# Router scores and mirrored rows from the raw input, with the norm applied afterwards

## The chip, the cores and the metric

The kernel runs on one core of a Trainium2 chip. The metric is the device time of one execution in microseconds, as the median of several runs. All stages run one after another on the same core; TensorE (PE), VectorE (DVE), ScalarE (ACT), GpSimd (POOL) and the queue engine SyncE (SP) work side by side within a stage.

## The reference, cut to what matters

The input x has 16 rows of 512 tokens with 128 features. Four layers follow each other, each on a layer norm of x and each added to x: a routed mirror layer ("attn_a"), a mixture of experts, an attention, and the mixture of experts again. Only the first and the routing into the second are touched. Of attn_a only this is left, since its second scatter overwrites the first:

```python
h = layernorm(x)
rw = einsum('bld,d->bl', h, router_w[0]) + router_b[0]
topk_value, topk_index = top_k(rw, 128)          # of 512 tokens
output = zeros_like(h)
output = output.at[barange, topk_index].set(h[barange, l - 1 - topk_index])
x = x + output
```

So each chosen token gets the normalised row of its mirror token (l - 1 - index) added, and every other token stays. The mixture of experts then normalises x, multiplies it by eight centroids, takes the largest, and runs two 128 x 512 matrices of that expert with a relu between.

## The kernel before

Tokens are held as 64 tiles of 128 tokens in `tiles[P, 64, 257]`: columns 128 to 255 are the raw row, 0 to 127 a normalised row, the last column a token number. Four tiles (TPB) make one of the 16 rows of x, and a quarter is 16 tiles.

The first stage is `setup()`, a block of engine programs that run side by side and wait for each other through semaphores. SP loads x in four quarters (L228), then the expert weights (L232 to L234). VectorE takes bn_stats of each quarter's tiles (L349), then a chain of 15 small steps (`norm_step`, L82 to L110) that gives `scale` and `bias` per token. ScalarE writes the normalised rows into columns 0 to 127 (L252). GpSimd multiplies eight tiles at a time by the router row (L294, `prod`), VectorE sums them to scores `rw` (L343) and adds the router's bias (L367). TensorE turns the scores (L314), VectorE finds the 128 largest of each row in 16 rounds of max and match_replace (L373, L374) and makes the mask `chosen` (L375, L377). Between the turning of the scores and that of the mask TensorE multiplies the normalised rows by a mirror matrix, four tiles to a PSUM bank (L322), and ScalarE copies the banks to `mirrored` (L258). TensorE's program is in order: the scores' transposes come ahead of the mirror matmuls.

The second stage is `route()`, again one block. GpSimd numbers the tokens with an iota (L604), multiplies the mirrored rows by the mask, eight tiles at a time (L610), and clears the pad rows (L412, L413); behind these come its 64 scatters (L619), one indirect transfer of a tile's 128 rows each, from `tiles` into the experts' sorted rows in memory. VectorE starts with a copy (L536); `statistics(r)` adds eight masked tiles (L543) and takes bn_stats (L547), `norms` runs the small steps, `sums` (L562) adds normalised rows, `place` finds expert and place. Two rounds of statistics and norms stand ahead of the loop, and the statistics of round r + 2 stand ahead of the placing of round r. ScalarE normalises (L508), TensorE turns rows and multiplies by the centroids (L484, L491). The scatters of round r wait for its nine placing steps and its sums. SP sends two large blocks of pad rows as soon as they are cleared (L471), and SP and ScalarE one per expert at the end (L420). The block ends when all scatters have landed.

Then `experts(0)`, `attention` and `experts(1)` run, each a block of its own.

Of the kernel before, what the change touches and what calls it, by code (L numbers as in the profile page):

```python
# [147 lines left out]
def build(nc, x, router_w, router_b, w_qkv, w_out, cent, ln_g, ln_b, w1, b1, w2, b2, rope, out):  # L148
# [11 lines left out]
    def ps(name, shape, dt=F32, to=ctx):  # L160
        return to.enter_context(nc.psum_tensor(name, shape, dt))
# [4 lines left out]
    with ctx:  # L166
# [24 lines left out]
        def setup():  # L191


            with ExitStack() as own:
# [14 lines left out]
                p_mir = [ps(f"p_mir{n}", [P, TPB, D], to=own) for n in range(2)]  # L209
# [10 lines left out]
                dv, scales_ready, h_ready = sem("a_dv"), sem("scales_ready"), sem("a_h_ready")  # L220

                with nc.Block() as block:
# [16 lines left out]
                    def _(act):  # L239
# [7 lines left out]
                        for q in range(4):  # L247
                            act.wait_ge(scales_ready, q + 1)
                            with act.Fori(2 * q, 2 * q + 2) as r:
                                for k in range(8):  # L250
                                    one = bass.ds(8 * r + k, 1)
                                    last = act.activation(tiles[:, one, 0:D], tiles[:, one, D:2 * D], ACT.Identity,  # L252
                                                          bias=bias[:, 0, one], scale=scale[:, 0, one])
                                last.then_inc(h_ready, 1)
                        with act.Fori(0, B // 2) as r:
                            for n in range(2):
                                act.wait_ge(mir_done, 2 * r + n + 1)
                                act.activation(mirrored[:, bass.ds(8 * r + 4 * n, 4), :], p_mir[n][:], ACT.Copy)\  # L258
                                   .then_inc(mir_free, 1)

                    @block.gpsimd
                    def _(pool):
# [26 lines left out]
                        def products(r):  # L289
                            for k in range(2):  # L290
                                hold(pool, h_ready, 2 * r + k + 1, passed)
                                if not (isinstance(r, int) and r == 0):
                                    hold(pool, score_done, 2 * r + k - 1, passed)
                                pool.tensor_tensor(prod[k][:], tiles[:, bass.ds(16 * r + 8 * k, 8), 0:D],  # L294
                                                   router[:, 0:D].unsqueeze(1).broadcast_to((P, 8, D)), ALU.mult)\
                                    .then_inc(prod_done, 1)

                        products(0)
                        with pool.Fori(1, NT // 16) as r:
                            products(r)  # L300

                    @block.tensor
                    def _(pe):
# [6 lines left out]

# [17 lines left out]
                        with pe.Fori(1, B // 2) as r:  # L328
                            mirror_rows(r)
# [1206 lines left out]
```

## Time and profile before

| | us |
|---|---|
| median of three runs (1564.83 to 1572.15) | 1564.96 |
| the profiled execution's own time | 1568.97 |
| its span, from first to last instruction | 1567.2 |
| setup, span time 0 to 85.6 | 85.6 |
| routing until the last scatter, 85.6 to 211.0 | 125.4 |
| last scatter to the experts' first load, 211.0 to 219.0 | 8.0 |
| the other stages, 219.0 to 1567.2 | 1348.2 |

Over the whole span PE is busy 80%, DVE 78%, ACT 65% and POOL 41%, but these are averages over stages with different limits. For a change in the first two stages the order of instructions there is what counts: which engine starts last, and what it waited for.

### The profile page before, as it was taken

How to read it: one execution, taken by the hardware profiler on the slowest of the kernel's cores; microseconds unless marked ns; L12 is line 12 of the kernel's file. 1: busy time of each engine (PE TensorE's matmuls, PEld its weight loads, DVE VectorE, ACT ScalarE, POOL GpSimd, SP SyncE). 2: the span in 40 equal slices, each digit the busy share in tenths (PEclk: the TensorE clock that was granted, in tenths of full speed). 3: DMA queues.
4: the chain of work that ended last, by engine and by line, in shares of the span. 5: the costliest groups of instructions: out<-in, count | busy, mean ns of one | idle time of the engine just before them, and what ended most of it. 6: DMA issues, size and time to landing. Idle time of an engine off the chain costs nothing. (4 is left out here: it accounts for less than half of the span.)

```text
span 1567.2 us, 37399 instructions
## 1 busy us (share of the span) xinstructions
PE 1246.7 (80%) x9119; PEld 666.0 (42%) x9120; DVE 1215.1 (78%) x3674; ACT 1023.4 (65%) x2323; POOL 637.4 (41%) x637
## 2 busy tenths in 40 slices
PE   0416439993589999999989989989999998828997
PEld 0415439993223333333323323333333332218997
DVE  7788526665699999999989989999999997145664
ACT  4418415551217888888878878878888887724654
POOL 2256735556134413524614614614633611043554
PEclk9955559996559999999999999999999999958998
DMA  7012323331000000000000000000000000023332
GB/s 229 0 54 73 126 80 97 103 103 47 13 1 15 16 2 16 29 16 16 29 17 17 29 17 16 29 18 15 29 23 2 22 23 16 8 68 92 103 102 68
DMA packets 59963, 69.67 MB, mean 44 GB/s; under 512 B 8939, under 2 KB 49188, under 8 KB 59812
## 3 DMA queue, kind: packets, MB, share of 16 engines
q1 hardware_dynamic: 47808, 40.50, 9.2%
q0 software_dynamic: 10752, 26.30, 5.0%
q8 instruction: 67, 1.10, 0.3%
q10 hardware_dynamic: 1252, 1.08, 0.3%
q14 instruction: 84, 0.69, 0.2%
HBM read 36.57 MB, written 30.49 MB: 43 GB/s over the span
## 5 line engine op out<-in xcount | busy, mean ns | idle before, releaser
L1097 DVE TENSOR_REDUCE neg<-p_max 128x1 f32<-128x512 f32 x1024 | 674.4, 678 | 74.2 <-PE p_max L1384 70.7
L1271 ACT ACTIVATE prob<-p_s 128x512 f32<-128x512 f32 x1024 | 582.1, 606 | 164.1 <-PE p_s L1345 154.7
L1384 PE MATMUL p_max<-k_t,q_t 64*128 64x512 bf16 x1024 | 344.6, 400 | 51.9 <-DVE neg L1097 38.7
L1345 PE MATMUL p_s<-q_t,k_t 64*128 64x512 bf16 x1024 | 356.2, 389 | 11.7 <-ACT prob L1271 10.7
L763 ACT ACTIVATE hid<-p_hid,pack 128x128 f32<-128x128 f32 x576 | 164.3, 368 | 187.9 <-PE p_hid L723 187.8
L1359 PE MATMUL p_o<-prob,val 128*32 128x512 f32 x2048 | 275.4, 609 | 9.5 <-ACT o_t L1277 6.4
L1384 PEld LDWEIGHTS p_max<-k_t,q_t 64*128 64x128 bf16 x1024 | 75.4, 94 | 352.9 <-DVE neg L1097 291.0
L1009 POOL COPY val<-qkv 128x512 f32<-128x512 f32 x16 | 10.1, 631 | 397.7 <-PE p_o L1359 384.8
L678 DVE COPY w_blk<-w_sb 128x512 f32 x144 | 61.6, 428 | 130.1 <-PE p_hid L723 85.8
L732 PE MATMUL p_res<-w_sb,hid 128*128 x1152 | 155.0, 278 | 2.9 <-issue 1.9
L723 PE MATMUL p_hid<-xn_t,w_blk 128*128 128x128 f32 x1152 | 155.6, 279 | 0.0
L723 PEld LDWEIGHTS p_hid<-xn_t,w_blk 128*128 128x128 f32 x1152 | 143.4, 196 | 0.5 <-issue 0.4
L732 PEld LDWEIGHTS p_res<-w_sb,hid 128*128 128x128 f32 x1152 | 140.5, 192 | 6.6 <-issue 5.4
L1345 PEld LDWEIGHTS p_s<-q_t,k_t 64*128 64x128 bf16 x1024 | 84.3, 93 | 90.7 <-ACT prob L1271 86.1
L772 POOL DMA_INDIRECT x<-res,x_ids x72 | 72.6, 1008 | 84.6 <-DVE res L690 77.9
L772 POOL DMA_INDIRECT out_dram<-res,x_ids x72 | 70.9, 985 | 87.4 <-DVE res L690 80.5
L1024 POOL DMA_INDIRECT sorted<-image,x_row x64 | 62.6, 978 | 95.6 <-DVE x_row L135 81.0
L1266 ACT ACTIVATE q_t<-p_b 128x512 bf16<-128x512 bf16 x128 | 78.8, 616 | 30.3 <-PE p_b L1371 30.3
L716 PE MATMUL p_xn<-ident,x_blk 128*128 128x128 f32 x144 | 40.6, 282 | 60.9 <-DMA x_blk<-sorted 60.9
L619 POOL DMA_INDIRECT sorted<-tiles,row_i x64 | 69.0, 1078 | 36.3 <-issue 34.4
L1359 PEld LDWEIGHTS p_o<-prob,val 128*32 128x32 f32 x2048 | 41.4, 108 | 82.1 <-issue 67.5
L1414 PE MATMUL p_b<-wt,hn_t 128*128 128x384 f32 x128 | 67.0, 609 | 4.6 <-ACT qkv L1227 2.9
(235 smaller groups left out, 1915.7 us busy)
## 6 DMA issues: line engine op xcount, KB each, us to landing
x_blk<-sorted SPq DMA_DIRECT2D x144, 128.5 KB, 2.0
xb<-x SPq DMA_DIRECT2D x16, 256.0 KB, 3.4
xr<-x SPq DMA_DIRECT2D x16, 256.0 KB, 3.1
q_t<-neg_t SPq DMA_DIRECT2D x192, 4.0 KB
sorted<-pads SPq DMA_DIRECT2D x2, 1028.0 KB, 7.0
w_sb<-in_L_ffn_W_dram SPq DMA_DIRECT2D x1, 2048.0 KB, 10.2
x<-res,x_ids POOLq DMA_INDIRECT x72, 2.3
out_dram<-res,x_ids POOLq DMA_INDIRECT x72, 2.3
```

Source lines behind the costliest of these rows:

```text
L619: pool.indirect_dma_start(rows, bass.IndirectOffsetOnAxis(row_i[:, i:i + 1], 0), tiles[:, i, :], None).then_inc(sent, 16)
L723: last = pe.matmul(p_hid[k % 2][:, c, :], w1_blk[:, k % 2, c * P:(c + 1) * P], xn_t[:, k % 2, :], start=True, stop=True)
L732: last = pe.matmul(p_res[k % 2][:, 0:D], hid[:, k % 2, c, :], w2_sb[:, bass.ds(e * FC + c, 1), :], start=(c == 0), stop=(c == FC - 1))
L763: last = act.activation(hid[:, k % 2, c, :], p_hid[k % 2][:, c, :], ACT.Relu, bias=b1_t[:, bass.ds(e * FC + c, 1)])
L772: pool.indirect_dma_start(dst, bass.IndirectOffsetOnAxis(ids[:, k % RING:k % RING + 1], 0), res[:, k % RING, :], None).then_inc(out_sent[k ...
L1097: dve.tensor_reduce(neg[:, j, 2 * g + a:2 * g + a + 1], max_bank(n)[:], AX.X, ALU.max, negate=True)\
L1266: act.activation(q_t[par][:, g, :], p_bb[:, 0:L], ACT.Copy).then_inc(query_ready, 1)
L1271: act.activation(prob[s % 2][:, k, :], p_s[k % 2][:], ACT.Exp, scale=SCALE)\
L1345: pe.matmul(p_s[k % 2][:], k_t[par][rows, h // 2, t * P:(t + 1) * P], q_t[par][rows, h // 2, :], start=True, stop=True).then_inc(s_done, 1)
L1359: last = pe.matmul(p_o[VW * j:VW * (j + 1), :], val[par][:, at:at + VW], prob[s % 2][:, j, :], start=(t == 0), stop=(t == TPB - 1))
L1384: pe.matmul(max_bank(n)[:], q_t[par][slot(a), g, j * P:(j + 1) * P], k_t[par][slot(a), g, :], start=True, stop=True).then_inc(max_done, 1)
L1414: pe.matmul(p_b[:, 0:3 * D], hn_t[:, j * P:(j + 1) * P], wt[:, 0:3 * D], start=True, stop=True).then_inc(qkv_done, 1)
```

## The change

The router's products and the mirror matmuls read the raw rows. For the scores, GpSimd multiplies raw rows, and VectorE applies the norm to the sums: rw = sum(x w) scale + bias sum(w) + router bias (three operations over all 64 columns). For the mirror rows, TensorE multiplies raw rows, ahead of the scores' transposes in its program, into four banks; TensorE also turns `scale` and `bias` with the mirror matrix, VectorE copies them to `turned`, and ScalarE applies them while it empties the banks, tile by tile. The norm chain runs over two halves of 32 tiles, not four quarters. In routing, GpSimd's masking is gone, so that its clearing of pad rows comes right behind its iota; VectorE's `statistics` uses, for each of the eight tiles, one scalar_tensor_tensor that multiplies by the mask and adds.

```diff
--- before.py
+++ after.py
@@ -206,7 +206,11 @@
...
 p_ch = ps("p_ch", [P, 512], to=own)
-p_mir = [ps(f"p_mir{n}", [P, TPB, D], to=own) for n in range(2)]
+p_st = ps("p_st", [P, 512], to=own)
+p_mir = [ps(f"p_mir{n}", [P, TPB, D], to=own) for n in range(4)]
+turned = sb("turned", [P, 2, NT], to=own)
+shift = sb("shift", [P, NT], to=own)
+w_sum = sb("w_sum", [P, 1], to=own)
 x_in = [sem(f"x_in{q}") for q in range(4)]
@@ -244,19 +249,16 @@
...
         act.dma_start(rrow[:, D:D + 1], router_b.rearrange("(a n) -> a n", a=1)).then_inc(small_in, 16)
-        for q in range(4):
-            act.wait_ge(scales_ready, q + 1)
-            with act.Fori(2 * q, 2 * q + 2) as r:
-                for k in range(8):
-                    one = bass.ds(8 * r + k, 1)
-                    last = act.activation(tiles[:, one, 0:D], tiles[:, one, D:2 * D], ACT.Identity,
-                                          bias=bias[:, 0, one], scale=scale[:, 0, one])
-                last.then_inc(h_ready, 1)
-        with act.Fori(0, B // 2) as r:
-            for n in range(2):
-                act.wait_ge(mir_done, 2 * r + n + 1)
-                act.activation(mirrored[:, bass.ds(8 * r + 4 * n, 4), :], p_mir[n][:], ACT.Copy)\
-                   .then_inc(mir_free, 1)
+        for half in range(2):
+            act.wait_ge(turned_ready, half + 1)
+            with act.Fori(2 * half, 2 * half + 2) as r:
+                for n in range(4):
+                    act.wait_ge(mir_done, 4 * r + n + 1)
+                    for j in range(TPB):
+                        one = bass.ds(16 * r + TPB * n + TPB - 1 - j, 1)
+                        last = act.activation(mirrored[:, bass.ds(16 * r + TPB * n + j, 1), :], p_mir[n][:, j, :],
+                                              ACT.Identity, bias=turned[:, 1, one], scale=turned[:, 0, one])
+                    last.then_inc(mir_free, 1)
     @block.gpsimd
@@ -286,18 +288,14 @@
         hold(pool, router_ready, 1, passed)
-        def products(r):
+        for q in range(4):
+            hold(pool, x_in[q], 16, passed)
             for k in range(2):
-                hold(pool, h_ready, 2 * r + k + 1, passed)
-                if not (isinstance(r, int) and r == 0):
-                    hold(pool, score_done, 2 * r + k - 1, passed)
-                pool.tensor_tensor(prod[k][:], tiles[:, bass.ds(16 * r + 8 * k, 8), 0:D],
+                if q:
+                    hold(pool, score_done, 2 * q + k - 1, passed)
+                pool.tensor_tensor(prod[k][:], tiles[:, 16 * q + 8 * k:16 * q + 8 * k + 8, D:2 * D],
                                    router[:, 0:D].unsqueeze(1).broadcast_to((P, 8, D)), ALU.mult)\
                     .then_inc(prod_done, 1)
-
-        products(0)
-        with pool.Fori(1, NT // 16) as r:
-            products(r)
     @block.tensor
@@ -307,26 +305,39 @@
...
           .then_inc(pack_done, 1)
+
+        def mirror_rows(r, quarter):
+            for n in range(4):
+                if quarter:
+                    pe.wait_ge(mir_free, 4 * r + n - 3)
+                for j in range(TPB):
+                    last = pe.matmul(p_mir[n][:, j, :], mirror[:],
+                                     tiles[:, bass.ds(16 * r + TPB * n + TPB - 1 - j, 1), D:2 * D],
+                                     start=True, stop=True)
+                last.then_inc(mir_done, 1)
+
+        def turn_scales(half):
+            pe.wait_ge(scales_ready, half + 1)
+            now = slice(32 * half, 32 * half + 32)
+            pe.matmul(p_st[:, 64 * half:64 * half + 32], mirror[:], scale[:, 0, now], start=True, stop=True)
+            pe.matmul(p_st[:, 64 * half + 32:64 * half + 64], mirror[:], bias[:, 0, now],
+                      start=True, stop=True).then_inc(turned_done, 1)
+
+        pe.wait_ge(x_in[0], 16)
+        mirror_rows(0, 0)
+        turn_scales(0)
+        pe.wait_ge(x_in[1], 16)
+        mirror_rows(1, 1)
+        turn_scales(1)
+        for q in (2, 3):
+            pe.wait_ge(x_in[q], 16)
+            mirror_rows(q, q)
         pe.wait_ge(rw_ready, 1)
...
         last.then_inc(rwT_done, 1)
-
-        def mirror_rows(r):
-            pe.wait_ge(h_ready, r + 1)
-            for n in range(2):
-                need(pe, mir_free, 2 * r + n - 1)
-                for j in range(TPB):
-                    last = pe.matmul(p_mir[n][:, j, :], mirror[:],
-                                     tiles[:, bass.ds(8 * r + 4 * n + TPB - 1 - j, 1), 0:D],
-                                     start=True, stop=True)
-                last.then_inc(mir_done, 1)
-
-        mirror_rows(0)
-        with pe.Fori(1, B // 2) as r:
-            mirror_rows(r)
         pe.wait_ge(chosen_ready, 1)
@@ -343,28 +354,38 @@
...
                    .then_inc(score_done, 1)
-        for q in range(4):
-            dve.wait_ge(x_in[q], 16)
-            for i in range(16 * q, 16 * q + 16):
-                last = dve.bn_stats(st[:, i, :], tiles[:, i, D:2 * D])
-            last.then_inc(stats_done, 1)
-            dve.wait_ge(stats_done, q + 1)
-            now = slice(16 * q, 16 * q + 16)
+        for half in range(2):
+            for q in (2 * half, 2 * half + 1):
+                dve.wait_ge(x_in[q], 16)
+                for i in range(16 * q, 16 * q + 16):
+                    last = dve.bn_stats(st[:, i, :], tiles[:, i, D:2 * D])
+                last.then_inc(stats_done, 1)
+                if q == 0:
+                    dve.wait_ge(pack_done, 2)
+                    dve.tensor_copy(pack[:], p_pack[:, 0:56])
+                    dve.tensor_copy(router[:], p_pack[:, 64:64 + D + 1]).then_inc(router_ready, 1)
+                if q == 2:
+                    reduce_scores(0)
+            dve.wait_ge(stats_done, 2 * half + 2)
+            now = slice(32 * half, 32 * half + 32)
             for i in range(NORM_STEPS):
...
             dve.sem_inc(scales_ready, 1)
-            if q == 0:
-                dve.wait_ge(pack_done, 2)
-                dve.tensor_copy(pack[:], p_pack[:, 0:56])
-                dve.tensor_copy(router[:], p_pack[:, 64:64 + D + 1]).then_inc(router_ready, 1)
-            else:
-                reduce_scores(q - 1)
-        reduce_scores(3)
+            if half == 0:
+                dve.wait_ge(router_ready, 1)
+                dve.tensor_reduce(w_sum[:], router[:, 0:D], AX.X, ALU.add).then_inc(sum_ready, 1)
+            dve.wait_ge(turned_done, half + 1)
+            dve.tensor_copy(turned[:, :, now], p_st[:, 64 * half:64 * half + 64]
+                            .rearrange("p (k n) -> p k n", k=2)).then_inc(turned_ready, 1)
+        for q in range(1, 4):
+            reduce_scores(q)
         dve.wait_ge(score_done, NT // 8)
-        dve.wait_ge(router_ready, 1)
-        dve.tensor_scalar(rw[:], rw[:], router[:, D:D + 1], None, ALU.add).then_inc(rw_ready, 1)
+        dve.wait_ge(sum_ready, 1)
+        dve.tensor_scalar(shift[:], bias[:, 0], w_sum[:], router[:, D:D + 1], ALU.mult, ALU.add)
+        o.run(dve.tensor_tensor(rw[:], rw[:], scale[:, 0], ALU.mult))
+        dve.tensor_tensor(rw[:], rw[:], shift[:], ALU.add).then_inc(rw_ready, 1)
         dve.wait_ge(rwT_done, 1)
@@ -376,6 +397,7 @@
...
         dve.wait_ge(chosen_in, 1)
+        dve.wait_ge(mir_free, B)
         dve.sem_inc(passed, 1)
         def table_memory(n, own):
@@ -537,11 +559,12 @@
         dve.wait_ge(dv, 1)
         def statistics(r):
-            eight = bass.ds(CH * r, CH)
-
-            dve.wait_ge(masked, r + 1)
-            dve.tensor_tensor(tiles[:, eight, D:2 * D], tiles[:, eight, D:2 * D],
-                              mirrored[:, eight, :], ALU.add).then_inc(x1_ready, 1)
+            for n in range(CH):
+                one = bass.ds(CH * r + n, 1)
+                last = dve.scalar_tensor_tensor(tiles[:, one, D:2 * D], mirrored[:, one, :],
+                                                chosen[:, n % TPB, bass.ds(2 * r + n // TPB, 1)],
+                                                tiles[:, one, D:2 * D], ALU.mult, ALU.add)
+            last.then_inc(x1_ready, 1)
             hold(dve, x1_ready, r + 1, passed)
@@ -604,11 +627,6 @@
...
             .then_inc(pad_ready, 1)
-        with pool.Fori(0, B // 2) as r:
-            two = mirrored[:, bass.ds(CH * r, CH), :].rearrange("p (b j) d -> p b j d", j=TPB)
-            picked = chosen[:, :, bass.ds(2 * r, 2)].rearrange("p j b -> p b j").unsqueeze(3)
-            pool.tensor_tensor(two, two, picked.broadcast_to((P, 2, TPB, D)), ALU.mult)\
-                .then_inc(masked, 1)
         fill_pads(pool, pads, pad_ready)
```

## Rows read from the trace of the kernel before

**Rows 1.** Busy time by stage: length, busy us (instructions) of PE, PEld, DVE, ACT, POOL.

```profile
0.00:57.20 57.20, 1.05 (x3) 0.68 (x4) 40.16 (x147) 27.74 (x67) 19.92 (x25) 1.00 0.54 157
...
85.60:122.70 37.10, 7.10 (x44) 6.21 (x44) 32.75 (x98) 11.90 (x31) 19.80 (x11) 0.50 0.18 57
122.70:211.00 88.30, 41.92 (x276) 38.36 (x276) 50.10 (x238) 45.91 (x115) 69.00 (x64) 0.50 0.31 106
211.00:219.00 8.00, 0.00 (x0) 0.00 (x0) 0.00 (x0) 0.00 (x0) 0.00 (x0) 0.50 0.05 16
```

**Rows 2.** Timeline of the setup: start us, duration us, engine, line, operation [idle before].

```profile
7.49 3.19 DVE L349 BATCH_NORM_STATS2 st<-tiles 128x6 f32<-128x128 f32 x16 [7.36 <-DMA tiles<-in_L_attn_a_x_dram]
...
13.92 0.18 DVE L110 SCALAR_TENSOR_TENSOR a_bias<-a_scale,a_mean 128x16 f32<-128x16 f32 x1
...
18.33 0.37 SPq L232 DMA_DIRECT2D b_sb<-in_L_ffn_b_dram  x1
...
19.11 2.21 POOL L294 TENSOR_TENSOR prod<-tiles,router 128x1024 f32<-128x1024 f32 x1 [15.73 <-ACT tiles L252]
19.32 2.04 DVE L107 SCALAR_TENSOR_TENSOR a_u<-a_t,a_scale 128x16 f32<-128x16 f32 x1
...
46.91 2.35 DVE L343 TENSOR_REDUCE rw<-prod 128x8 f32<-128x1024 f32 x2
...
57.23 0.25 DVE L367 TENSOR_SCALAR rw<-rw,router 128x64 f32<-128x64 f32 x1
```

**Rows 3.** Timeline of the start of routing.

```profile
85.82 0.25 POOL L604 IOTA tiles<- 128x64 int32 x1 [29.88 <-POOLq L222]
85.85 0.24 DVE L536 COPY taken<-region_e 128x8 f32<-128x8 f32 x1 [0.45 <-PEq L222]
86.13 15.99 POOL L610 TENSOR_TENSOR mirrored<-mirrored,chosen  x8
...
94.58 0.16 DVE L91 TENSOR_TENSOR r_t<-st 128x8 f32<-128x8 f32 x1
94.66 1.88 DVE L92 TENSOR_TENSOR r_v<-st 128x8 f32<-128x8 f32 x1
...
100.31 5.29 DVE L100 TENSOR_SCALAR r_w<-r_v 128x8 f32<-128x8 f32 x1
...
102.07 3.50 POOL L412 MEMSET pads<- 128x4096 f32 x1
...
107.83 1.22 DVE L543 TENSOR_TENSOR tiles<-tiles,mirrored 128x1024 f32<-128x1024 f32 x1
```

**Rows 4.** Timeline of the scatters: two of VectorE's additions, one long scatter, the last.

```profile
131.73 1.23 DVE L543 TENSOR_TENSOR tiles<-tiles,mirrored  x1 [0.64 <-issue]
...
131.99 1.81 POOL L619 DMA_INDIRECT sorted<-tiles,row_i  x1 [0.30 <-issue]
...
140.66 1.22 DVE L543 TENSOR_TENSOR tiles<-tiles,mirrored  x1 [0.60 <-issue]
...
209.98 0.97 POOL L619 DMA_INDIRECT sorted<-tiles,row_i  x1 [0.31 <-issue]
```

**Rows 5.** Timeline of the setup: ScalarE's eight normalisations, TensorE's transposes of the scores.

```profile
15.75 3.19 ACT L252 ACTIVATE tiles<-tiles,a_bias,a_scale  x8
...
57.54 1.03 PE L314 MATMUL p_rw<-ident,rw 128*16 128x128 f32 x4 [48.32 <-DVE rw L367]
```

**Rows 6.** Line of the mirror matmuls, 58 to 59 us: ns min/median/max, starts.

```profile
L322 PEld LDWEIGHTS p_mir<-tiles,mirror x4: 333/333/333, 58.2 to 58.8; 128*128 128x128 f32 x4
```

**Rows 7.** Timeline of the expert stage: a tensor_scalar with two pointers.

```profile
221.79 0.41 DVE L680 TENSOR_SCALAR xn_t<-p_xn,pack 128x128 f32<-128x128 f32 x1 [2.07 <-PE p_xn L716]
```

**Rows 8.** Timeline of the start of the attention stage: a clearing and VectorE beside it.

```profile
383.25 3.51 POOL L949 MEMSET stack<- 128x4096 bf16 x1
383.26 0.16 DVE L1072 SCALAR_TENSOR_TENSOR v_b<-t_b,v_b 128x4 f32<-128x4 f32 x1
383.46 3.33 DVE L1074 TENSOR_SCALAR v_b<-v_b 128x4 f32<-128x4 f32 x1
```

More of the change, by code:

```diff
@@ L219, in setup @@
                 stats_done = sem("a_stats_done")
-                dv, scales_ready, h_ready = sem("a_dv"), sem("scales_ready"), sem("a_h_ready")
+                dv, scales_ready, turned_done, turned_ready = sem("a_dv"), sem("scales_ready"), sem("turned_done"), sem("turned_ready")
+                sum_ready = sem("a_sum_ready")
                 with nc.Block() as block:
@@ L454, in s @@
                     return sem(f"{name}0")
-                masked, x1_ready, norm_done, place_step = s("masked"), s("x1_ready"), s("norm_done"), s("place_step")
+                x1_ready, norm_done, place_step = s("x1_ready"), s("norm_done"), s("place_step")
                 h_ready, xn_ready, sum_done = s("h_ready"), s("r_xn"), s("r_sum")
```

## The prediction

> **What bounds the kernel now.** I read the busy times by stage first [rows 1]. The change touches only what lies ahead of 219 us: the setup (0 to 85.6 us, its score part up to 57.2), the start of routing (85.6 to 122.7), the scatters (122.7 to 211.0) and a drain of 8.0 us in which no engine works. The expert and attention stages behind 219 us, to the end of the span at 1567.2, keep their code and their data, and the first of them starts when the scatters have landed; so what is won or lost ahead of 219 us should come out whole at the end.
>
> Then the order of instructions in each stretch. In the setup VectorE is the thread: bn_stats, then a chain of small norm steps, per quarter of the rows, and the sum of the scores [rows 2]. It doesn't run alone: a quarter's scores wait for ScalarE's normalised rows and then for GpSimd's products of 2.2 us each, and one norm step of 0.17 us stands 2.04 us because a product runs on GpSimd [rows 2]. bn_stats (3.19 us for 16) and the reduce (2.35 us for two) show no such stretch. From the finished scores at 57.48 us (57.23 + 0.25) to 85.6 it is the transposes and the top-128, which the change leaves alone.
>
> At the start of routing GpSimd multiplies the mirrored rows by the chosen mask, 8 operations in 15.99 us, and behind them clears the pad rows (3.50 us) [rows 3]. VectorE's norm steps for the first eight tiles crawl beside it: 1.88 us for L92, 5.29 us for L100, which waits through the last mask and the clearing. That chain, done without waits, would be over some 15 us earlier.
>
> From 122.7 us GpSimd is the bound: 64 scatters at 1.28 us (0.97 + 0.31) would be 81.9 us; they take 88.3 [rows 1, 4]. The rest is scatters that took longer, like the one of 1.81 us, which ends 0.84 us after VectorE's 1.22 us addition does [rows 4]. VectorE's eight tiles come round every 8.93 us there (131.73 to 140.66), GpSimd's eight scatters every 11 (8 x 1.28 and the stretch of one): VectorE has about 2 us to spare per round.
>
> **The change part by part: the setup.** ScalarE's 64 normalisations and their 2 us hand-overs leave the score path; GpSimd multiplies raw rows as soon as the router row is there. I walk VectorE's new order with the durations of [rows 2]. Quarter 0's bn_stats ends at 10.68; the two copies that stood behind the norms now come first, to 11.1. The rows of x arrive one quarter after another: the first lets bn_stats start at 7.49, the last lets SP go on at 18.33, so one every 3.6 us, the second at about 11.1. bn_stats to 14.3. GpSimd's first two products run from 11.3 to 15.7, so the norms for half 0 are held to 15.7; unheld they take 3.4 us for 16 columns (10.7 to 14.1), say 3.7 for 32: 19.4. Turning scale and bias on TensorE and copying them back is new: a group of four small transposes took 1.03 us [rows 5], so 1.0 us twice: 20.4. bn_stats 23.6, reduce of quarter 0 to 25.9, bn_stats 29.1 (GpSimd's next two products end at 29.3), norms 33.0, turning 34.0. From there products and reduces alternate: reduce 36.4, four products of 2.2 us from 35.3 to 44.0 with the reduces under them, the last reduce 45.2, three small operations 0.7: scores ready at 45.9 instead of 57.5, so 11.6 us earlier.
>
> One thing can be later: TensorE's transposes of the scores are queued behind all mirror matmuls. The last eight groups of four can start at 34.0 only, behind the second turning. When TensorE came out of idleness, the weight loads of the mirror matmuls took 333 ns each and came 0.2 us apart [rows 6]; with the matmuls a little slower than that, 0.21, eight records to a group (two to a tile) make 1.7 us, eight groups 13.6, and the end is 47.6. If matmuls are quicker, ScalarE paces them, at 0.40 us a tile (3.19 us for eight) [rows 5]: about 42. So nothing to 1.7 us; I take 0.6, and the setup is **11.0 us** shorter. ScalarE's 64 evictions (some 26 us at that pace) are over near 50, and so VectorE's new wait for them, with nothing but the block's end behind it, is met long before; the top-128, which runs to about 74, hides them, and without that cover they would cost the 4 us by which they outlast the scores.
>
> **The start of routing.** The eight masks (15.99 us) go. VectorE instead adds with eight scalar_tensor_tensor per eight tiles. No row shows one of 128x128. bn_stats on the same tile, 16 in 3.19 us, gives 0.2 us each, or 1.7 us for eight; the dearest near row, a tensor_scalar with two pointers that reads PSUM, 0.41 us [rows 7], gives 3.3 us. I take 1.8 us, near the bn_stats, as both stream 128 columns: 0.6 more than the 1.22 us addition it replaces.
>
> The clearing moves up to the front, behind an iota, and so beside VectorE's first instruction, a copy of 128x8. What waits for what is the question of this stretch. In the attention stage a scalar_tensor_tensor took its usual 0.16 us while a clearing ran, and the tensor_scalar behind it stood 3.33 us until it ended [rows 8]. So the additions run beside the clearing, but the copy ahead of them may not, and they wait for it. Before, the copy (0.24 us from 85.85) ended with the iota at 86.07 and the mask came after a small gap [rows 3]. Now the clearing follows the iota at once, as it followed the last mask at 102.07, and there L100, already waiting, was not let in between [rows 3]. I take the copy as held: additions start 3.9 us into the block (iota 0.25, clearing 3.5), take 1.8, bn_stats 1.7 with its hand-over, norms 3.4: 10.8 us from block start, where it was 107.83 - 85.82 = 22.0. That is 11.2 us; a copy let in would give 3.4 us more. Two more sets of additions, 0.6 each, stand ahead of the first scatter: **10.0 us** left (bounds 5.5 by the dear price, 13.7 with the copy let in and the cheap one).
>
> SP's transfers of pad rows wait for the clearing and move forward with it, into a stretch where nothing else is transferred and nobody waits for them.
>
> **The scatters.** Their number and their 1.28 us stay. One 1.22 us addition per round becomes eight of 0.2 us. A scatter seems to need VectorE's operation to end once, early: 131.99 to 133.80, the addition ending at 132.95 [rows 4]. About 0.8 us is lost so in each of five rounds, 4 us in all; behind a 0.2 us operation it would lose 0.2 at most, if GpSimd is let in between two that follow closely. It was when L92, issued right behind L91, still stood for the next mask (1.88 us) [rows 3]. Bounds: 4.0 won, or, if all eight hold on as one of 1.7 us, 0.5 more in five rounds, 2.5 lost. I take **2.5 us** won. VectorE's longer rounds, 8.93 + 0.6 and perhaps as much again for the addresses of eight instructions, stay under 11.
>
> The Trainium skill, "SBUF — State Buffer", section "Who interferes with whom", infers that writing the descriptors of GpSimd's transfers needs the write side of a port pair, of which a tensor_tensor takes the read side alone; by that the addition stretches no scatter, and the first of the two scatter rivals below holds. The row on the 1.81 us scatter disagrees.
>
> **Sum.** 11.0 + 10.0 + 2.5 = 23.5 us off the profiled execution's 1568.97 us (span 1567.2), 1545.5. That execution lies 4.0 us above the median of the runs, 1564.96; carried to the median it is 1541.5, which I forecast.
>
> **Rivals.** *The copy is let in* before the clearing: 3.4 us more, 1538. For it: the copy got through once, beside the iota; against: L100 did not. *The scatters keep their stretch*, because it doesn't come from the addition's length, or because eight additions hold on as one: the 2.5 us aren't won, or 2.5 are lost, 1544 to 1546.5; against it speaks the row on L92. *The setup gives less*, because mirror matmuls and evictions paced by one another keep TensorE from the score transposes: with 1.7 us late and the dear addition, 1547. *No change that can be told*, within 7.8 us (0.5%, about what a measurement of this kernel can tell from no change): the time ahead of 219 us would have to be given back behind it, or two thirds of the gain lost; nothing in [rows 1] shows a later event that is fixed in time. *Slower:* each of the eight additions waits for a scatter in progress, as L107 waited for a product [rows 2]. Then a round of VectorE is 8.93 - 1.22 + 8 x 1.28 = 17.9 us instead of 11 for GpSimd, 6.9 us in each of five rounds, 34 us lost against the 21 won ahead of the scatters: 1578. It decides from 0.9 us per addition, where five rounds lose the 21. Against it: the short VectorE steps between the scatters keep the 8.93 us round now, while a scatter is nearly always running.
>
> **How the numbers follow.** Copy held, 0.45; copy let in, 0.2; scatters keep their stretch, 0.17; setup and additions dearer, 0.1; within 0.5%, 0.05; slower, 0.03. The bounds of the terms add up to 13 and 29 us, and not all ends come together; 1535 to 1552 leaves out the last two cases and the far ends. Faster by over 0.5%: 0.92; within: 0.05; slower: 0.03.
>
> **What would show it.** Scores ready near 46 us and the score transposes at once behind; the setup's end near 74.6; VectorE's copy at the start of routing long (3.5 us) or short; eight additions in 1.8 us; the first scatter 21 us earlier than 122.7; the scatters from first to last in 86 us; experts starting near 196 us. The forecast is wrong if the additions cost over 0.4 us each, if a late mirror group holds the scores, or if later stages move by more than 2 us.

## The result and the profile after

The changed kernel takes 1553.64 us, the median of six runs (1549.0 to 1557.77), against 1564.89 before: ratio 0.9919, 95% interval 0.9896 to 0.9943. That is faster by 11.3 us (0.8%), not by the 23.5 forecast, and 1.6 us above the range. The profiled execution took 1551.55 us (span 1549.7), 2.1 us under its median; that of before lies 4.0 us over its own, so the spans differ by more than the medians do. Stages are compared below.

The busy times by stage, columns as in [rows 1]: scores, rest of the setup, start of routing, scatters, drain.

```profile
0.00:45.45 45.45, 22.18 (x140) 21.10 (x141) 31.38 (x117) 24.16 (x65) 19.76 (x25) 0.89 0.68 197
45.45:73.32 27.87, 1.22 (x8) 0.79 (x8) 24.93 (x52) 1.18 (x4) 0.00 (x1) 0.53 0.00 0
73.32:101.20 27.88, 7.10 (x44) 6.21 (x44) 25.76 (x119) 11.95 (x31) 3.76 (x3) 0.50 0.25 76
101.20:187.65 86.45, 41.95 (x276) 38.33 (x276) 55.74 (x273) 45.84 (x114) 67.25 (x64) 0.50 0.33 109
187.65:195.57 7.92, 0.00 (x0) 0.00 (x0) 0.00 (x0) 0.00 (x0) 0.01 (x1) 0.50 0.05 17
```

The timeline of the changed kernel: the end of the scores and the start of routing.

```profile
45.17 0.22 DVE L388 TENSOR_TENSOR rw<-rw,shift 128x64 f32<-128x64 f32 x1
45.45 0.61 PE L339 MATMUL p_rw<-ident,rw 128*16 128x128 f32 x4 [3.19 <-DVE rw L388]
...
73.32 0.24 POOL L627 IOTA tiles<- 128x64 int32 x1 [29.92 <-POOLq L227]
73.34 3.66 DVE L558 COPY taken<-region_e 128x8 f32<-128x8 f32 x1 [0.46 <-PEq L227]
73.44 3.54 POOL L434 MEMSET pads<- 128x4096 f32 x1
...
77.03 2.19 DVE L564 SCALAR_TENSOR_TENSOR tiles<-mirrored,chosen,tiles 128x128 f32<-128x128 f32 x8
79.37 1.64 DVE L570 BATCH_NORM_STATS2 st<-tiles 128x6 f32<-128x128 f32 x8
...
84.26 0.18 DVE L110 SCALAR_TENSOR_TENSOR r_bias<-r_scale,r_mean 128x16 f32<-128x16 f32 x1
...
101.20 1.17 POOL L637 DMA_INDIRECT sorted<-tiles,row_i  x1 [24.12 <-issue]
```

The scores are ready at 45.39 and TensorE turns them at once. The setup ends at 73.32 (85.82 in [rows 3]). VectorE's copy is held for as long as the clearing runs, 3.66 us. Then the eight additions take 2.19 us, and no norm step waits: bn_stats and the whole chain run from 79.37 to 84.44, where single steps stood 1.88 and 5.29 us in [rows 3]. The first scatter comes at 101.20.

The scatters of the changed kernel, and the first load of the experts.

```profile
111.37 2.47 DVE L564 SCALAR_TENSOR_TENSOR tiles<-mirrored,chosen,tiles  x8 [0.66 <-issue]
...
112.94 1.06 POOL L637 DMA_INDIRECT sorted<-tiles,row_i  x1 [0.31 <-issue]
...
115.55 1.28 DVE L585 TENSOR_TENSOR tiles<-tiles,h_f 128x512 f32 x2
115.58 2.12 POOL L637 DMA_INDIRECT sorted<-tiles,row_i  x1 [0.30 <-issue]
...
186.68 0.97 POOL L637 DMA_INDIRECT sorted<-tiles,row_i  x1 [0.30 <-issue]
...
195.57 0.37 SPq L685 DMA_DIRECT2D x_blk<-sorted  x1
```

From first to last 85.48 us (87.24 before: 209.98 - 122.74). The experts start at 195.57 instead of 219.00: **23.4 us** are won up to there, as forecast. By the medians about half of it is lost again, in a stage whose code nobody touched. In this pair of profiles the time behind the scatters is 5.9 us longer (1549.7 - 195.57 = 1354.1 against 1348.2): attention's rounds take 12.3 us more, the stretch ahead of them 4.0 less, and the other stages 2.4 less. The first run below shows that stretch to differ by as much between two executions of one kernel.

That stage is attention. Its loop over the 16 rows of x (`over_rows`) is unrolled for the first and the last rows, and TensorE has a real loop of two rows in between, with three jumps back. They fall into the rounds 6, 8 and 10, counted from 1 by SP's loads of `xr` and measured from one load to the next (called "rows" in the quoted expectations):

```
us per round       5     6     7     8     9    10    11
before          56.4  61.6  56.1  61.5  55.4  59.5  56.1
after           56.8  64.5  56.2  64.2  55.4  64.6  56.4
```

TensorE at the first jump, timeline of before, and its windows (after the five engines' busy times: granted clock, DMA).

```profile
810.88 0.38 PE L1384 MATMUL p_max<-k_t,q_t 64*128 64x512 bf16 x1 [3.26 <-issue]
...
806.00:810.00 4.00, 1.62 (x14) 0.62 (x14) 1.78 (x3) 1.22 (x3) 0.00 (x0) 1.00 0.04 10
810.00:814.00 4.00, 3.12 (x14) 0.49 (x16) 1.82 (x7) 1.47 (x3) 0.00 (x0) 0.66 0.03 6
814.00:818.00 4.00, 3.90 (x28) 1.07 (x28) 3.44 (x11) 3.40 (x8) 1.64 (x2) 0.92 0.00 0
```

The same of the changed kernel.

```profile
782.24 0.60 PE L1402 MATMUL p_max<-k_t,q_t 64*128 64x512 bf16 x1 [4.51 <-issue]
...
785.16 1.94 PE L1377 MATMUL p_o<-prob,val 128*32 128x512 f32 x8 [1.67 <-ACT prob L1289]
...
778.00:782.00 4.00, 0.00 (x0) 0.00 (x0) 0.00 (x0) 0.00 (x0) 0.00 (x0) 0.87 0.01 4
782.00:786.00 4.00, 2.09 (x9) 0.46 (x12) 1.74 (x7) 1.47 (x3) 0.00 (x0) 0.50 0.02 4
786.00:790.00 4.00, 4.00 (x28) 1.11 (x24) 2.03 (x7) 1.94 (x4) 0.61 (x1) 0.50 0.02 4
790.00:794.00 4.00, 4.00 (x28) 1.22 (x32) 3.21 (x8) 3.61 (x9) 3.04 (x4) 0.85 0.19 66
```

At the jump TensorE waits for nothing that the profile shows ("issue"): 3.26 us before, 4.51 after, with every engine idle in the window 778 to 782. After the longer stop the granted clock is 0.50 (1.2 of 2.4 GHz) for two windows, where before had 0.66 and 0.92, and a second stop follows, 1.67 us ahead of p_o, put down to ScalarE; the p_max matmul takes 0.60 us instead of 0.38. The instruction queue, which brings TensorE's program in packets of 16384 bytes, moved 67 packets before and 71 after (the page's part 3), and 4 at each of the first two jumps (in 16 us around them), where before had 2 and 3. The change made the mirror matmuls a straight run: 52 more of four instructions each, less 11 others, so 197 more of TensorE's instructions stand ahead of attention. 18255 instructions (9127 + 9128) in 71 packets are 257 to a packet, and 272 in the kernel before (9119 + 9120 in 67): a rough count, as waits and increments aren't among them and packets can be fetched twice.

### The profile page after: what moved, and what is told of

The parts are those of the page before. It is cut to its first block and busy times, and to the rows that moved or that the text cites. A ratio compares the mean times of both kernels' runs of the same rounds, so it can differ in the third digit from the quotient of the medians.

```text
span 1549.7 us, 37269 instructions
## 1 busy us (share of the span) xinstructions
PE 1251.6 (81%) x9127; PEld 669.9 (43%) x9128; DVE 1203.4 (78%) x3699; ACT 1011.8 (65%) x2307; POOL 619.7 (40%) x629
## 5 line engine op out<-in xcount | busy, mean ns | idle before, releaser
L1363 PE MATMUL p_s<-q_t,k_t 64*128 64x512 bf16 x1024 | 357.3, 390 | 11.6 <-ACT prob L1289 10.6
```

What stands on the lines that cost most here:

```text
L1363: pe.matmul(p_s[k % 2][:], k_t[par][rows, h // 2, t * P:(t + 1) * P], q_t[par][rows, h // 2, :], start=True, stop=True).then_inc(s_done, 1)
```

## The experiments

The theory to test is **placement** (P): the loop's own code is the same, but it begins elsewhere in a packet, each jump back waits longer, and the clock stays low for longer behind it. The rivals: the time is lost because attention now starts at another moment, or it is a matter of single executions. Idle instructions on TensorE (each adds to a semaphore that nobody waits for at that point) move the loop and, as long as TensorE has time for them, change nothing else.

**The changed kernel again**, no edit, as the measure of what executions differ by.

> The changed kernel once more, unchanged. Ahead of the experts the profiled execution of after is 23.4 us shorter (219.00 to 195.57 us), but the attention stage is about 8 us longer, most of it in the rows of attention that begin with a jump back of TensorE's loop (61.6, 61.6 and 59.5 us before; 64.5, 64.2 and 64.6 after). Theory P (placement): this is a property of the program and comes again: the same three rows again near 64.5 us, the time again near 1553. Theory R (it changes from run to run): the three rows lie anywhere between 59 and 65 us, and the time between 1545 and 1558.

1554.69 us, ratio 0.9922 (0.9905 to 0.9938); rounds 6, 8, 10: 64.3, 64.6, 65.0 us. The loss repeats. The experts started at 195.66. The stretch from attention's first load to round 1 was 110.1 us here and 105.7 in the first profile, and that from the last of these loads to the second experts 86.9 and 81.1: so much differs between executions of one kernel, and the argument rests on no such difference.

**Before, with the loop moved to where the change puts it.**

```diff
+                        for _ in range(197):
+                            pe.sem_inc(passed, 1)
                         pe.wait_ge(rw_ready, 1)
```

> The kernel before with 197 idle semaphore increments on TensorE in the setup, where it waits for the scores anyway (idle from 9 to 57 us). 197 is by how much the change makes TensorE's program longer ahead of attention (52 matmuls of four instructions, less 11 others). Theory P: the attention loop then lies where it lies in the changed kernel, each of the three rows with a jump back takes some 64.5 us instead of 60 to 61.5, and the kernel is about 10 us slower than before, 1575. Theory T (the attention stage is longer because it starts at another time or in another state of the engines): the same as before, 1565, and the three rows as before. Slower by the idle increments themselves: none, they are hidden.

1576.54 us, ratio 1.0060 (1.0040 to 1.0079): 10 us slower by idle instructions. The experts start at 218.98, as before. TensorE at the first jump:

```profile
806.65 0.60 PE L1386 MATMUL p_max<-k_t,q_t 64*128 64x512 bf16 x1 [4.54 <-issue]
...
806.00:810.00 4.00, 1.24 (x4) 0.23 (x4) 1.74 (x7) 1.47 (x3) 0.00 (x0) 0.50 0.03 8
810.00:814.00 4.00, 3.90 (x22) 1.23 (x24) 1.39 (x5) 1.35 (x3) 0.61 (x1) 0.50 0.01 4
```

The long stop and the halved clock are there, without the change: its edits are not needed for the loss, and neither is an earlier start of attention.

**After, with the loop moved back** (197 + 59 = 256).

```diff
                         last.then_inc(rwT_done, 1)
+                        for _ in range(59):
+                            pe.sem_inc(passed, 1)
```

> The changed kernel with 59 idle semaphore increments on TensorE after the scores' transposes, where it waits 26 us for the mask. With them its program is 256 instructions longer than before's ahead of attention, about one packet of its instruction queue (18255 instructions of TensorE to 71 packets of q8). Theory P: the loop lies in its packet as in the kernel before, the three rows go back to 60 to 61.5 us, and the kernel takes about 1543, as forecast from the stages ahead. Theory T: 1553.6, the three rows as in the changed kernel.

1542.97 us, ratio 0.9860 (0.9831 to 0.9889). The jump, and the windows around it:

```profile
784.58 0.38 PE L1404 MATMUL p_max<-k_t,q_t 64*128 64x512 bf16 x1 [2.76 <-issue]
...
782.00:786.00 4.00, 1.43 (x12) 0.36 (x12) 1.00 (x4) 0.79 (x2) 0.00 (x0) 1.00 0.04 10
786.00:790.00 4.00, 3.90 (x32) 1.22 (x28) 4.00 (x15) 3.90 (x9) 1.50 (x2) 1.00 0.00 0
```

The stop is 2.76 us, and the clock stays at 1.00. It doesn't behind every short stop. At this run's second jump, of 2.75 us (first matmul at 900.25):

```profile
900.00:904.00 4.00, 3.75 (x16) 0.57 (x16) 1.77 (x8) 1.47 (x3) 0.39 (x1) 0.50 0.03 8
904.00:908.00 4.00, 4.00 (x28) 1.37 (x27) 3.70 (x11) 3.63 (x8) 1.55 (x3) 0.74 0.02 6
```

Read from the first matmul behind each of the three stops, the first 4 us had a clock of 1.00, 0.50 and 0.67 here, 0.57, 0.50 and 1.00 in before, and 0.50, 0.50 and 0.51 in the changed kernel; the next 4 us 1.00, 0.78 and 0.91, then 1.00, 0.74 and 1.00, then 0.50, 0.55 and 0.64. So the clock falls behind most stops, and behind the long ones it stays low for longer.

At equal places the change is worth 23.6 us by the medians (1566.54 - 1542.97; by the ratio 21.9, interval 17.4 to 26.5) or, at the bad place, 21.9 (1576.54 - 1554.69): near the forecast's sum, from two pairs on one chip.

**Other places: 187 and 315 idle instructions, and 123** (together with the copy's edit, below). 315 is 59 + 256.

> The changed kernel with 59 + 128 idle instructions on TensorE, half a packet on from the place of the kernel before. Placement theory: rows 6, 8 and 10 alone move, each by some us (sum between 178 and 196 us; 181 at 59, 193 without idle instructions), the other rows and the stages ahead stay within 1.5 us, and the time is between 1540 and 1556. If placement did not matter, the sum would stay at 193 and the time at 1554. Which of the two ends a half packet gives, the theory does not say.

> The changed kernel with 59 + 256 idle instructions on TensorE. 256 instructions are about one packet of the instruction queue (18255 TensorE instructions against 71 packets of 16384 bytes). Placement theory: what counts is where in a packet the loop begins, so 315 must behave as 59 did: rows 6, 8, 10 together about 181 us (59: 58.9 + 60.9 + 60.8), one packet more in the instruction queue, time 1543 us (1540 to 1547). Rival (the idle instructions help in another way, by their number or by a delay): rows 6, 8, 10 unlike those of 59, time anywhere between 1540 and 1560. The stages ahead unchanged in both.

> The changed kernel without the copy in the routing block and with 123 idle instructions, a place a quarter of a packet on from that of the kernel before. At 0.14 us each they end some 17 us after the score transposes, ahead of the next transposes 26 us later, so the setup keeps its end (iota 73.5 to 75). Placement theory: between the two places measured on either side (rows 6, 8 and 10 together 181 us with 59 idle instructions, 178 with 187), so near 179 to 181, and a ratio to the kernel before near 0.982. If the three rows rise back towards 193, a good place is narrower than a quarter of a packet, and the ratio is near 0.988.

```
idle instr.     three stops, us      rounds 6+8+10   ratio
after + 0       4.51 4.24 4.22           193.2       0.9919
after + 59      2.76 2.75 2.83           180.6       0.9860
after + 123     3.24 3.15 3.39           184.8       0.9828 (without the copy)
after + 187     2.88 2.83 2.85           178.3       0.9857
after + 315     3.17 2.68 2.60           181.9       0.9988
before          3.26 2.76 2.69           182.6       1
before + 197    4.54 4.13 4.48           195.1       1.0060
```

The rounds at 315 equal those at 59 within 1.3 us, as a period of 256 would have it. It doesn't show the period, as 123 and 187 lie within 4.3 and 2.3 us of 59 too; the change with 256 idle instructions, which by the period must be bad again, was not run. At every other place tried the loop stands well; only that of the change is bad. Of its 10.6 us over before (193.2 - 182.6) the stops themselves are 4.3 (12.97 - 8.71); the rest, by difference, comes behind them, where the low clock and the second stops stand. The time at 315 was mis-forecast for another reason, and the row says it:

```profile
93.76 0.58 PE L346 MATMUL p_ch<-ident,chosen_r 16*128 16x16 f32 x4 [47.72 <-issue]
```

The idle instructions, which the profile doesn't count as busy, take TensorE 47.7 us for 315, 0.15 us each, in a gap that is 26 us long at 59 of them. The mask came 20.4 us late (routing starts at 95.04 instead of 74.65), and the whole run is 20 us slower (0.0128 x 1566): early delay comes out whole where the later stages' places are equal. At 187 it cost 1.7 us. What was expected for the time at 315 missed this.

That jump and fetch belong together agrees with the Trainium skill, "Runtime: NRT & Kernel Launch", section "Instruction fetch mechanics": instructions come in blocks of 16 KiB, 256 instructions, and a taken branch to a place outside the present window has to fetch it first. The same section calls crossing a block boundary "mostly hidden"; the jumps here stop TensorE for 2.6 to 4.8 us each, by where the loop stands. That TensorE waits for just these packets is inferred from the dependence on place and from the packets (71 in each of the four runs at the bad place, 67 to 69 in the ten others); no row names a releaser.

**The copy taken out of the routing block**, into the end of the setup, so that the additions stand first.

```diff
                         dve.wait_ge(mir_free, B)
+                        dve.wait_ge(const_ready, 1)
+                        o.run(dve.tensor_copy(taken[0][:], region_e[:]))
...
-                        dve.tensor_copy(taken[:], region_e[:]).then_inc(dv, 1)
-                        dve.wait_ge(dv, 1)
+                        dve.sem_inc(dv, 1)
```

> The changed kernel with VectorE's copy of 128x8 at the start of routing moved to the end of the setup, behind the wait for the evictions. In the changed kernel that copy stands 3.66 us behind GpSimd's clearing (73.34 to 77.00), and the eight additions start when it ends. If the copy alone is held by the clearing: the additions run beside it in 2.2 us, the first scatter comes 3.4 to 3.6 us earlier relative to the setup's end, and the kernel is 3.4 us faster than the changed one, 1550. Rival: the additions are held by the clearing too: then they start at the same 77.0 us and the time stays 1553.6.

> The changed kernel with both edits at once: the copy of the region starts taken out of the routing block (VectorE does it at the end of the setup), and 59 idle instructions in TensorE's program so that the attention loop lies where the kernel before has it. If the two costs are separate, the gains add: first scatter about 24.4 us behind the iota in place of 27.9, experts starting near 193, rows 6, 8 and 10 of the attention near 59 to 61 us instead of 64 to 65, and a time of 1543.0 - 3.4 = 1539.5 us (1535 to 1543; the copy's own run lay 7.7 us under the changed kernel, not 3.4, which would put it at 1535). If the routing's gain is eaten later, the time stays at 1543.

```profile
74.81 0.25 POOL L628 IOTA tiles<- 128x64 int32 x1 [30.51 <-POOLq L227]
74.93 3.54 POOL L436 MEMSET pads<- 128x4096 f32 x1
74.94 2.19 DVE L565 SCALAR_TENSOR_TENSOR tiles<-mirrored,chosen,tiles 128x128 f32<-128x128 f32 x8 [0.54 <-PEq L227]
```

The eight additions run beside the clearing at their usual 2.19 us, and the first scatter comes 24.3 us behind the iota instead of 27.9: 3.5 us, as the prediction priced the copy. Alone it gave 1546.99 us, ratio 0.9873 (0.9857 to 0.9890), which is 7.7 us under the changed kernel and not the 3.4 expected. The loop still stands badly there (rounds 6, 8 and 10 together 194.1 us), and where the other 4 us come from is not shown. With 59 idle instructions 1543.33 on a chip where before took 1570.1, ratio 0.9826 (0.9804 to 0.9849), so 5.3 us below 0.9860, within the intervals of the 3.5. The gains add.

**What is left of the long scatters.** First the two additions of `h_f` (L585) made one column each. Here the sum of the normed rows isn't formed.

```diff
-   dve.tensor_tensor(four, four, h_f[k][:], ALU.add).then_inc(sum_done, 1)
+   part = tiles[:, bass.ds(CH * r + TPB * k, TPB), D:D + 1]
+   dve.tensor_tensor(part, part, part, ALU.add).then_inc(sum_done, 1)
```

> The changed kernel with 59 idle instructions and with the two large additions of a routing round (128 x 512, two inputs in SBUF, 1.28 us together) made one column each, so the sum of the normed rows is not formed. If these additions are what stretches one scatter of each round to 2.12 us, the 16 long scatters fall to about 1.0 us each; the eight-scatter rounds are then near 8 x 1.27 = 10.2 us, first to last scatter falls from 85.5 to below 83 us, and the experts start 2 to 10 us earlier (how far the rounds follow the scatters, and not the chain that feeds them, is what the run tells). Time 1533 to 1543 against 1543 of the kernel with the additions. If another operation stretches the scatters, first to last stays at 85.5 and the time at 1543.

Ratio 0.9817 (0.9789 to 0.9844). No scatter takes over 1.17 us, first to last is 80.8 us instead of 85.5, and the experts start at 190.7 (197.2). So these additions cost 4.7 us of that stage. There are 4 long scatters, one a round, not the 16 that the expectation counted.

Then the same additions in other forms, all with the full sum: as four of 128 x 128 each; as scalar_tensor_tensor with a constant 1.0; and with that 1.0 read from a column in SBUF.

```diff
+   for j in range(TPB):
+       one = tiles[:, bass.ds(CH * r + TPB * k + j, 1), D:2 * D]
+       last = dve.tensor_tensor(one, one, h_f[k][:, j:j + 1, :], ALU.add)
...
+   dve.scalar_tensor_tensor(four, four, 1.0, h_f[k][:], ALU.mult, ALU.add)
...
+   dve.scalar_tensor_tensor(four, four, ones[:, 0:1], h_f[k][:], ALU.mult, ALU.add)
```

> The same, with each of the two 128 x 512 additions of a routing round made as four of 128 x 128. If what holds GpSimd's scatter is the length of one VectorE operation with two inputs in SBUF, the 2.1 us scatters become two or more of some 1.2 to 1.4 us, first to last scatter falls from about 84.3 by 1 to 4 us, and the time by as much. If each round's scatter waits until the whole run of additions is through, or the sum of the holds is the same, first to last stays within 1 us and the time too; with eight more instructions a round it can be up to 1.5 us dearer.

> The changed kernel with 59 idle instructions, without the copy in the routing block, and with the two 128 x 512 additions of a routing round written as scalar_tensor_tensor (times 1.0, plus the second input) in place of tensor_tensor; same inputs, same result. In the runs so far a scatter that starts while a tensor_tensor addition runs takes 2.0 to 2.6 us, ending 0.87 us after it, but one that starts inside a run of scalar_tensor_tensor additions takes 1.0 to 1.1 us. If it is the operation that holds GpSimd, no scatter takes more than 1.2 us now, first to last scatter is near 81 us where it was 84.3 (82.25 to 84.35 by how many were held), and the ratio to the kernel before near 0.980 to 0.982 where it was 0.9826. If it is the two large inputs in SBUF that hold it, whatever the operation, the long scatters stay, at 2 us or more, and so do first to last and the time.

> The kernel with scalar_tensor_tensor additions, the number 1.0 now read from a column of SBUF (as the mask is by the eight additions of the change) in place of a constant in the instruction. With the constant, three scatters of 2.15 to 2.17 us stayed and first to last scatter took 84.6 us. Neither the operation (that run) nor the 128 columns (additions made as four of 128 x 128) kept the scatters free, and the pointer is what is left of the differences to the eight additions, beside which no scatter passes 1.1 us. If the pointer is what lets GpSimd in, no scatter takes over 1.2 us but the first and first to last is near 81 to 82 us, the ratio 0.980 to 0.982. If it is where in a scatter the addition begins (a scatter begun 0.05 us or more ahead of it is not held), the long scatters stay or go by chance of that, near 82 to 85 us, and one that starts inside an addition still takes 2 us.

Timeline of the four-part additions, then of the constant, then of the pointer:

```profile
134.33 2.57 POOL L643 DMA_INDIRECT sorted<-tiles,row_i  x1 [0.30 <-issue]
134.35 1.68 DVE L590 TENSOR_TENSOR tiles<-tiles,h_f 128x128 f32 x8
```

```profile
113.03 0.97 POOL L640 DMA_INDIRECT sorted<-tiles,row_i  x1 [0.30 <-issue]
113.10 1.28 DVE L588 SCALAR_TENSOR_TENSOR tiles<-tiles,h_f 128x512 f32 x2
...
123.21 2.17 POOL L640 DMA_INDIRECT sorted<-tiles,row_i  x1 [0.30 <-issue]
123.23 1.27 DVE L588 SCALAR_TENSOR_TENSOR tiles<-tiles,h_f 128x512 f32 x2
```

```profile
102.86 1.40 DVE L588 SCALAR_TENSOR_TENSOR tiles<-tiles,ones,h_f 128x512 f32 x2
103.95 1.15 POOL L640 DMA_INDIRECT sorted<-tiles,row_i  x1 [0.30 <-issue]
...
123.32 0.97 POOL L640 DMA_INDIRECT sorted<-tiles,row_i  x1 [0.30 <-issue]
123.33 1.40 DVE L588 SCALAR_TENSOR_TENSOR tiles<-tiles,ones,h_f 128x512 f32 x2
```

Split, eight short additions hold a scatter for their whole length (2.57 us, ending 0.87 behind the last); first to last 84.8 against 83.0 unsplit, ratio 0.9832 (0.9814 to 0.9849) against 0.9828. With the constant, three scatters of 2.15 to 2.17 us stay; first to last 84.6, ratio 0.9831 (0.9804 to 0.9857). With the pointer none takes over 1.17 us, first to last is 81.0, and the kernel takes **1535.4 us against 1565.7: ratio 0.9814 (0.9798 to 0.9831)**. This version computes the whole of it and beats both kernels: 30.3 us under before. The 3.6 us to the constant's 84.6 are read from one execution each; the ratios' intervals overlap. The pointer costs 0.06 us an addition.

What the pointer does is shown only in part, as the rows also show that the start counts. With the constant, a scatter that started 0.07 us ahead of the addition (113.03) went through in 0.97 us, and three that started 0.01 to 0.02 us ahead were held. With the pointer, three that started 0.01 to 0.03 us ahead went through. But none started early inside an addition, and those that started near its end (103.95 and four more) ended 0.84 to 0.88 us behind it, as they do beside the other forms. So a scatter that starts together with the addition passes the form with the pointer and not the one with the constant. That one started inside is let in, and that the long scatters would stay away if the two met differently, is not shown: the expectation's rival, where in a scatter the addition begins, isn't ruled out. Between short additions with a pointer GpSimd does get in: the scatter at 112.94, inside the change's eight additions of 128 x 128, took 1.06 us, where eight of that size without one held theirs to the end. Why the pointer matters stays open.

## Why the prediction missed

**The step that failed** is the first one: that expert and attention stages "keep their code and their data", so that "what is won or lost ahead of 219 us should come out whole at the end". Code and data are the same, but a loop's place in TensorE's instruction stream is set by all that stands ahead of it. The unrolled mirror matmuls moved it; three jumps back cost 193.2 - 182.6 = 10.6 us more in their rounds. Of 23.4 us won in the profiles, 11.3 came out in the medians. With the loop moved back it is 23.6. The prediction named its own way to be wrong, "if later stages move by more than 2 us", and held no case for it; the rival of no change asked for an event "fixed in time", and this one is fixed in place. That the early sum of 23.4 us met the 23.5 is in part luck: the setup gave 1.5 us more, the other two terms 1.0 and 0.7 less.

**The setup**: 11.0 forecast, 12.5 measured (85.82 to 73.32). Scores at 45.4 for 45.9. The score transposes stood behind no mirror matmul, so the 0.6 us for that wasn't due, and they took 0.61 us, not 1.03: the granted clock was 1.00 from 42 to 47 us. Why is not shown: in the run with 59 idle instructions TensorE had worked until 2.59 us before them, nearer than the 3.19 here, and yet they took 1.02 us at a clock of 0.72 (45 to 47 us). There the setup ended at 74.65, a gain of 11.2.

**The start of routing**: 10.0 forecast, 9.0 measured (36.9 to 27.9 us). The copy was held, 3.66 us, as taken from [rows 3, 8]; the rival of a copy let in falls, and the run without it shows the 3.5 us by which it is dearer. The eight additions took 2.19 us, not 1.8: three sets make 1.2 us, less 0.2 as the first starts 3.7 us into the block and not 3.9, and these are the missing 1.0.

**The scatters**: 2.5 forecast, 1.8 measured. The long scatters beside the removed addition [rows 4] are gone, but not for the reason given, that each of the eight that replace it is short: the split additions are as short and hold a scatter for 1.6 us. The eight read a pointer and the split ones none; that this makes the difference here too is inferred. The prediction also left out a second stretch, beside the additions of `h_f`:

```profile
134.74 1.27 DVE L562 TENSOR_TENSOR tiles<-tiles,h_f 128x512 f32 x2
135.38 1.50 POOL L619 DMA_INDIRECT sorted<-tiles,row_i  x1 [0.30 <-issue]
```

Five such scatters lost some 0.5 us each in before. In the changed kernel four of these additions meet a scatter at its start and stretch it to 2.12 us, 1.15 lost each: this term, which the sum put at nothing, gave about 1.9 us back. The slower rival, each addition waiting for a scatter, falls: eight run in 2.46 to 2.48 us beside them.

**What the Trainium skill infers**, in "SBUF — State Buffer", section "Who interferes with whom", by which a tensor_tensor would stretch no scatter, does not hold here: with the additions cut to one column the 2.12 us scatters were gone. With another sentence of that section of the Trainium skill, "Issue order, not op shape, decides who blocks", the scatter at 113.03 agrees, which started 0.07 us ahead of the addition and took 0.97 us; those that started 0.01 to 0.02 us ahead and took 2.15 to 2.17 us do not, going by the recorded starts.

## What to carry to other kernels

An edit that changes the number of an engine's instructions can move a loop far behind it: read the "issue" idle at each jump back and the granted clock after it, before and after, and compare kernels at equal places by idle instructions, put where the engine has time for them (0.15 us each here). Where VectorE adds beside GpSimd's scatters, try the form that reads its scalar from SBUF, and look at when the scatters start as well as at how long they take. Price an early gain by stage, and then ask of each later stage what is fixed by place.

## What was not expected of the hardware

Idle instructions alone move this kernel by 10 to 12 us in either direction (1566.54 to 1576.54, 1554.69 to 1542.97). Behind the first stop of the changed kernel, of 4.51 us, the granted clock was 0.50 for 4 us and 0.50 for the next 4; behind one of 2.75 us it was 0.50 and then 0.78, and behind one of 2.76 it stayed at 1.00. A scatter that started 0.01 us ahead of an addition took 2.15 us where the addition's factor of 1.0 is a constant, and 0.97 where it is read from SBUF.
